# Attention of block 0 with four heads to a matmul: keys dense in 96 partitions, queries apart with zeros

## The diff under test

The keys of a quad's four heads lie dense in 96 partitions (three products, four heads, 8 features), the queries of each head stand in the same partitions with zeros in the places of the other heads, and a 97th partition holds ones (keys) and negated maxima (queries). One matmul of 512 columns gives the transposed scores of four heads; three instead of eight serve a quad. The scores keep their columns and contract over 96 partitions. There are two buffers of these tiles, for batches b and b+2, instead of one place per batch; 15 DMAs fill them instead of 4; GpSimd zeroes the queries' tile once. ScalarE regroups the weights of the projections so that the rotated halves come out in the order of the quads. GpSimd's selects are one to a bank instead of one or two. The tables of turns of all engines are new, in the later stages too; of these the diff shows the DMA queue's.

```diff
-    KS = SPLIT * DH0
-    GROUP = 32
+    GROUP = QUAD * DH0
+    ROWS = SPLIT * GROUP
...
-    stacks = sb("qk_stack", [(B - 1) * GROUP + KS + 1, H0, 2, S], F32R)
-    ones = sb("ones", [H0, S], F32R)
-    v = sb("v_aug", [P, B, T, H0, 32])
+    turned = sb("turned", [P, 4])
+    wqk = sb("wqk", [P, 4, D])
+    apart = sb("q_apart", [ROWS + 1, 2, NQ, QUAD, S], F32R)
+    dense = sb("k_dense", [ROWS + 1, 2, NQ, S], F32R)
+    v = sb("v_aug", [P, 2, T, H0, 32])
...
-                 (rope[:, :, :], I["rope0"], in_rope), (g.x[:, T:2 * T, :], tokens[1], in_x[1]),
+                 (rope[:, :, :].rearrange("p m s -> p (m s)"), I["rope0"].rearrange("(r n) m s -> n r (m s)", n=QUAD), in_rope),
+                 (turned[:, :], I["vec"][:, 0:4].rearrange("(r n) m -> n r m", n=QUAD), in_rope), (g.x[:, T:2 * T, :], tokens[1], in_x[1]),
...
             after(sp, s_hi, b)
             after(sp, s_lo, b)
-            rows = lambda part: stacks[b * GROUP + part * DH0:b * GROUP + (part + 1) * DH0].bitcast(F32)
-            src = lambda first, n: halves[:, first:first + n, :].bitcast(F32)
-            for dst, of in ((rows(1), src(0, 2)), (rows(2), src(2, 2)), (rows(0)[:, :, 0], src(2, 1)), (rows(0)[:, :, 1], src(1, 1))):
-                sp.dma_start(dst, of).then_inc(s_stack, 16)
+            after(sp, s_zero, p)
+            after(sp, s_S, b - 2, 12)
+            after(sp, s_ST, b - 2, 12)
+            for part, (of_q, of_k) in enumerate(((2, 1), (0, 1), (2, 3))):
+                sp.dma_start(dense[part * GROUP:(part + 1) * GROUP, p, :, :].bitcast(F32),
+                             halves[:, of_k, :].bitcast(F32)).then_inc(s_stack, 16)
+                for n in range(QUAD):
+                    at = part * GROUP + n * DH0
+                    sp.dma_start(apart[at:at + DH0, p, :, n, :].bitcast(F32),
+                                 halves[n * GROUP:(n + 1) * GROUP, of_q, :].bitcast(F32)).then_inc(s_stack, 16)
...
-                sp.dma_start(stacks[b * GROUP + KS:b * GROUP + KS + 1, q * QUAD:(q + 1) * QUAD, 0, :].bitcast(F32),
+                sp.dma_start(apart[ROWS:ROWS + 1, p, q, :, :].bitcast(F32),
                              negT[:, q % 2, :].bitcast(F32)).then_inc(s_row[q], 16)
...
-            (load(0), 0, (0,)),
-            (load(1), 0, (1,)),
-            (load(2), 0, (2,)),
-            (load(3), 0, (3,)),
-            (load(4), 0, (4,)),
-            (load(5), 0, (5,)),
-            (load(6), 0, (6,)),
-            (load(7), 0, (7,)),
-            (load(8), 0, (8,)),
-            (ones_rows, 0, (9,)),
-            (stack, 0, (10, 13, 19, 26,)),
-            (load(9), 0, (11,)),
-            (load(10), 0, (12,)),
-            (row(0), 0, (14, 21, 27, 31,)),
-            (row(1), 0, (15, 22, 28, 32,)),
-            (load(11), 0, (16,)),
-            (row(2), 0, (17, 23, 29, 33,)),
-            (load(12), 0, (18,)),
-            (row(3), 0, (20, 24, 30, 34,)),
-            (load_late, 0, (25,)),
+            (load(0), 0, (5,)),
+            (load(1), 0, (4,)),
+            (load(2), 0, (6,)),
+            (load(3), 0, (7,)),
+            (load(4), 0, (12,)),
+            (load(5), 0, (2,)),
+            (load(6), 0, (1,)),
+            (load(7), 0, (3,)),
+            (load(8), 0, (0,)),
+            (load(9), 0, (9,)),
+            (load(10), 0, (8,)),
+            (load(11), 0, (13,)),
+            (stack, 0, (15, 17, 22, 28,)),
+            (row(0), 0, (16, 21, 26, 31,)),
+            (row(1), 0, (19, 24, 27, 32,)),
+            (load(12), 0, (10,)),
+            (row(2), 0, (18, 23, 29, 33,)),
+            (load(13), 0, (11,)),
+            (row(3), 0, (20, 25, 30, 34,)),
+            (load_late, 0, (14,)),
...
         def proj_q(b, p):
             after(pe, s_hT, b)
             if b == 0:
-                pe.wait_ge(in_w, 16)
+                after(pe, s_wqk, 0)
             for j, m in enumerate(("q", "qr")):
-                last = nc.tensor.matmul(projbank[:, j * S:(j + 1) * S], w[:, MAT0[m], :], hT[:, p, :], start=True,
+                last = nc.tensor.matmul(projbank[:, j * S:(j + 1) * S], wqk[:, MAT0[m], :], hT[:, p, :], start=True,
                                         stop=True)
             last.then_inc(s_qk, 1)
...
-                        last = nc.tensor.matmul(bank[:, j * P:(j + 1) * P], queries(b, h, 0, P), keys(b, h, 0, P),
+                        last = nc.tensor.matmul(bank[:, j * P:(j + 1) * P], apart[0:ROWS, p, quad, j, 0:P], dense[0:ROWS, p, quad, 0:P],
                                                 start=False, stop=j == QUAD - 1)
...
-                        h = quad * QUAD + 2 * (k - 1) + j
-                        last = nc.tensor.matmul(bank[:, j * S:(j + 1) * S], queries(b, h, P, S), keys(b, h, 0, S),
+                        last = nc.tensor.matmul(bank[:, j * S:(j + 1) * S], apart[0:ROWS, p, quad, 2 * (k - 1) + j, P:S],
+                                                dense[0:ROWS, p, quad, :],
...
-                heads = [quad * QUAD + j for j in ((0, 1), (2, 3), (0, 1, 2, 3))[k]]
-                first = 0 if k < 2 else 1
-                n = S - first * P
-                for j, h in enumerate(heads):
-                    last = nc.tensor.matmul(bank[:, j * n:(j + 1) * n],
-                                            keys(b, h, first * P, (first + 1) * P, KS + 1), queries(b, h, first * P, S, KS + 1),
-                                            start=True, stop=True)
-                last.then_inc(s_ST, 1)
+                of_keys, of_queries = (slice(t * P, (t + 1) * P) for t in ((0, 0), (0, 1), (1, 1))[k])
+                nc.tensor.matmul(bank[:, :], dense[:, p, quad, of_keys], apart[:, p, quad, :, of_queries],
+                                 start=True, stop=True).then_inc(s_ST, 1)
...
-                    nc.tensor.matmul(out[:, 0:S], v[:, b, 0, h, :],
-                                     probs[:, quad % 2, j // 2, j % 2 * S:(j % 2 + 1) * S], start=True, stop=False)
-                    last = nc.tensor.matmul(out[:, P:S], v[:, b, 1, h, :],
+                    nc.tensor.matmul(out[:, 0:S], v[:, p, 0, h, :],
+                                     probs[:, quad % 2, 0:2, j * P:(j + 1) * P], start=True, stop=False)
+                    last = nc.tensor.matmul(out[:, P:S], v[:, p, 1, h, :],
...
-                    dve.wait_ge(in_rope, 16)
-                    dve.wait_ge(in_vec, 16)
+                    dve.wait_ge(in_rope, 32)
                 for part, name in enumerate(names):
                     nc.vector.scalar_tensor_tensor(rot[:, part, j, :], projbank[:, part * S:(part + 1) * S],
-                                                   col(g.vec, VEC[name]), rope[:, 2 * j + part, :], ALU.add,
+                                                   col(turned, VEC[name]), rope[:, 2 * j + part, :], ALU.add,
...
-                heads = probs[:, quad % 2, k, :].rearrange("p (h t q) -> p h t q", q=P, t=2 if k < 2 else 1)
-                n = heads.shape[1]
-                last = nc.gpsimd.affine_select(heads[:, :, 0, :], heads[:, :, 0, :], [[0, n], [1, P]], ALU.is_ge, 0.0, base=0,
-                                               channel_multiplier=-1)
-                if k < 2:
-                    last = nc.gpsimd.affine_select(heads[:, :, 1, :], heads[:, :, 1, :], [[0, n], [-1, P]], ALU.is_ge, 0.0, base=0,
-                                                   channel_multiplier=1)
-                last.then_inc(s_keep, 1)
+                heads = probs[:, quad % 2, k, :].rearrange("p (n q) -> p n q", n=QUAD)
+                later = -1 if k == 1 else 1
+                nc.gpsimd.affine_select(heads, heads, [[0, QUAD], [later, P]], ALU.is_ge, 0.0, base=0,
+                                        channel_multiplier=-later).then_inc(s_keep, 1)
...
+        def clear(n, p):
+            nc.gpsimd.memset(apart[:, n, :, :, :].bitcast(F32), 0.0).then_inc(s_zero, 1)
...
-        def ones_row(_, p):
-
-            act.wait_ge(in_ident, 16)
-            nc.scalar.activation(ones[:, :], g.ident[0:H0, 0:1].to_broadcast([H0, S]), ACT.Identity, bias=1.0,
-                                 scale=0.0).then_inc(s_ones, 1)
+        def regroup(_, p):
+            act.wait_ge(in_w, 16)
+            nc.scalar.activation(wqk[:, :, :].rearrange("p m (n r) -> p m n r", n=QUAD),
+                                 w[:, 0:4, :].rearrange("p m (r n) -> p m n r", n=QUAD), ACT.Identity).then_inc(s_wqk, 1)
...
-            nc.scalar.activation(v[:, b, :, :, 0:DH0], projbank[:, 0:S].rearrange("p (t h c) -> p t h c", t=T, h=H0),
+            after(act, s_pv, b - 2, NQ)
+            nc.scalar.activation(v[:, p, :, :, 0:DH0], projbank[:, 0:S].rearrange("p (t h c) -> p t h c", t=T, h=H0),
...
```

More of the change, by code:

```diff
@@ L248, in block0_attention @@
     END = B - 1
[L250 to L254, removed]
     def stacked(b):
-        return (b + 1) * 4 * 16
+        return (b + 1) * SPLIT * (1 + QUAD) * 16
     def sync(sp):
@@ L276, in load @@
             return stage
[L278 to L281, removed]
         def load_late(_, p):
```

(147 more changed lines are left out.)

429 lines of the change are left out of this document (157 added, 272 removed).

## The program it belongs to

```python
# x: (32, 256, 128); 16 heads of 8; window 128; B, S, D = x.shape
def proj(W, b):
    y = jnp.einsum('bsd,ed->bse', x, W) + b
    return y.reshape(B, S, H, Dh).transpose(0, 2, 1, 3)
q = apply_rope(proj(Wq, bq)) * Dh ** (-0.5)
k = apply_rope(proj(Wk, bk))
v = proj(Wv, bv)
scores = jnp.einsum('bhqd,bhkd->bhqk', q, k)
idx = jnp.arange(S)
rel = idx[None, :] - idx[:, None]
blocked = (rel > 0) | (rel < -WINDOW)
scores = jnp.where(blocked[None, None], -jnp.inf, scores)
probs = jax.nn.softmax(scores, axis=-1)
out = jnp.einsum('bhqk,bhkd->bhqd', probs, v)
out = out.transpose(0, 2, 1, 3).reshape(B, S, D)
return jnp.einsum('bsd,ed->bse', out, Wo) + bo
```

## Baseline

| | |
|---|---|
| time before, median of two runs | 529.4 us |
| the profiled execution's own time | 526.97 us |
| span of its slowest core, core 4 | 525.2 us, mean granted clock 0.798 |
| span of its fastest core, core 3 | 504.5 us, mean granted clock 0.920 |
| TensorE busy, core 4 | 449.6 us (86%) |
| VectorE, ScalarE, GpSimd busy, core 4 | 270.5, 263.8, 188.7 us |
| granted clock, 60 to 160 us | core 3: 1.00 in every stretch of 10 us; core 4: 0.50 in all but 100 to 110 us (0.84) |
| stretch of 10 us with the largest DMA rate after 130 us and before 230 us | core 3: 180 to 190 us; core 4: 200 to 210 us |
| DMA rate in the first fortieth of the span | 121 GB/s |

### Profiler output for the unedited kernel

The page is one execution under the profiler, slowest core; times in us unless marked ns, Lnnn a source line. Parts: engine busy times, 40 slices in busy tenths (PEclk is TensorE's granted clock), DMA queues, the critical chain, the costliest instruction groups (busy, mean ns, idle before and its releaser), DMA issues. The chain is left out here.

```text
span 525.2 us, 8496 instructions; the slowest of 8 cores (504.5 to 525.2 us)
## 1 busy us (share of the span) xinstructions
PE 449.6 (86%) x2978; PEld 325.2 (62%) x2978; DVE 270.5 (52%) x678; ACT 263.8 (50%) x627; POOL 188.7 (36%) x252
## 2 busy tenths in 40 slices
PE   3529699999999999987843678999999889999995
PEld 2315456655665667675622446778798667777894
DVE  4315223344233432455533899874327989844254
ACT  3102222242342254577642657788745548867662
POOL 0220322151312224234320486744315666723230
PEclk9999555665555565858855699999999979999999
DMA  4245231042000007000000530001101200011001
GB/s 121 32 48 64 37 54 19 2 100 29 0 2 1 0 2 229 2 0 2 0 0 0 167 82 22 1 1 34 31 1 60 72 20 33 2 32 31 1 2 40
DMA packets 15102, 18.10 MB, mean 34 GB/s; under 512 B 3226, under 2 KB 10708, under 8 KB 15060
## 3 DMA queue, kind: packets, MB, share of 16 engines
q1 hardware_dynamic: 15060, 17.56, 15.1%
HBM read 7.46 MB, written 0.52 MB: 15 GB/s over the span
## 5 line engine op out<-in xcount | busy, mean ns | idle before, releaser
L654 DVE TENSOR_REDUCE a_negm<-bank 128x2 fp32r<-128x512 f32 (+1 forms) x48 | 33.1, 691 | 70.2 <-PE bank L408 43.7
L2250 ACT ACTIVATE l_probs<-bank,l_negm,l_rn 128x128 f32<-128x128 f32 x128 | 56.9, 462 | 9.4 <-DVE l_negm L2042 9.2
L736 POOL TENSOR_SCALAR_AFFINE_SELECT a_probs<-a_probs 128x256 f32<-128x256 f32 (+1 forms) x48 | 23.2, 487 | 99.3 <-ACT a_probs L812 99.3
L2167 POOL TENSOR_TENSOR l_probs<-l_probs,l_rec 128x512 f32<-128x512 f32 x32 | 33.6, 1061 | 45.6 <-DVE l_rec L2050 45.6
L812 ACT ACTIVATE a_probs<-bank 128x512 f32<-128x512 f32 x48 | 27.8, 596 | 43.4 <-PE bank L447 43.1
L2151 POOL TENSOR_TENSOR l_qk<-l_ra,l_rb 128x512 f32<-128x512 f32 x32 | 40.8, 1281 | 12.9 <-DVE l_rb L2008 12.4
L447 PE MATMUL bank<-a_qk_stack 25*128 25x256 f32 (+1 forms) x128 | 36.2, 423 | 4.4 <-DMA a_qk_stack<-a_negT 4.4
L1799 PE MATMUL bank<-l_qkT 64*64 64x128 f32 x256 | 36.9, 285 | 0.0
L447 PEld LDWEIGHTS bank<-a_qk_stack 25*128 25x128 f32 x128 | 28.9, 306 | 10.0 <-DMA a_qk_stack<-a_negT 4.8
L1834 PE MATMUL bank<-l_pT,l_ve 128*64 128x64 f32 x256 | 32.6, 228 | 1.1 <-ACT l_oT L2273 1.1
L1724 PE MATMUL bank<-l_wsplit,l_hsplit 128*128 128x512 f32 x96 | 31.2, 442 | 1.8 <-DVE l_rb L2008 1.0
(11 more groups left out here) (271 smaller groups left out, 1114.8 us busy)
## 6 DMA issues: line engine op xcount, KB each, us to landing
a_qk_stack<-a_qk_halves SPq DMA_DIRECT2D x8, 256.0 KB
l_hv<-l_hsplit SPq DMA_DIRECT2D x8, 256.0 KB, 2.4
l_ve<-l_v SPq DMA_DIRECT2D x8, 256.0 KB, 3.2
l_wqkv<-in_wqkv SPq DMA_DIRECT2D x2, 768.0 KB, 4.6
a_qk_stack<-a_qk_halves SPq DMA_DIRECT2D x8, 128.0 KB
l_hs<-l_h SPq DMA_DIRECT2D x8, 128.0 KB, 2.4
l_ve<-l_v SPq DMA_DIRECT2D x8, 128.0 KB, 3.0
l_w<-in_w SPq DMA_DIRECT2D x2, 341.0 KB, 5.1
```

Source lines behind the costliest of these rows:

```text
L654: nc.vector.tensor_reduce(negm[:, p, h:h + n, 0 if k == 0 else 1], sbank[at % 2][:, :].rearrange("p (h k) -> p h k", h=n), axis=AX_X, op=A ...
L736: last = nc.gpsimd.affine_select(heads[:, :, 0, :], heads[:, :, 0, :], [[0, n], [1, P]], ALU.is_ge, 0.0, base=0, channel_multiplier=-1)
L2167: nc.gpsimd.tensor_tensor(probs[:, c, :, :], probs[:, c, :, :], rec[:, p, c, :].unsqueeze(2).to_broadcast([P, PAIRS, P]), ALU.mult).then_i ...
L2250: last = nc.scalar.activation(probs[:, c, k, :], sbank[c % 2][:, k * P:(k + 1) * P], ACT.Exp, bias=negm[:, p, c, k:k + 1], scale=rn[:, p, ...
```

## Timing with the edit

Change in run time: -3.4%.

The changed kernel takes 511.57 us, the median of 11 runs, against 528.0 us for the kernel before in the same series (10 runs): a ratio of 0.9663 with a 95% interval of 0.9626 to 0.9700, 3.4% faster. Ten of the runs reach from 509.2 to 514.4 us; the eleventh took 535.6 us with a lower clock on one die, and the ratio is taken from undisturbed runs alone, so it is not quite that of the medians.

A forecast was written before the change was run, and what follows sets the result against it. It took block 0's attention on the slowest core as bound by a never idle TensorE, its instruction times and clock. Sum: 529.4 - 11 (clock) - 11 (fewer matmuls) + 7 (start) = 514 us, range 494 to 536 us.

The forecast's parts named there:

- The clock's term: Block 0's attention, slowest core: scores over 96 or 97 partitions lift the clock part of the stage; up to 20 us, 11 counted.
- The matmuls' term: Block 0's attention: three 512-column transposed-score matmuls replace eight per group, 1.83 against 2.69 us; 14 us, 11 counted.
- the copies into the stacks: Start: fifteen copies instead of four, but to more partitions; TensorE had waited 9.56 us for the stacks; taken as even.
- The overlap: Block 0's attention: wide rows end two batches' matmuls running together in different partitions of the array; no size of its own.
- way to a slower kernel: Clock stays at 0.50, overlap ends, copies and late weights cost 15 us or more: about 541 us; slower by over 2%: 0.12.
- The start: Before the first projection and scores: later weights cost time, the fifteen copies count as even; 7 us lost.
- Late weights: Start: the projections' weights, fifth load before and now thirteenth, land near 19 us; first projection ran at 10.01 us before.

## Afterwards

### Why the prediction came out near the time, and which steps of it failed

The kernel was forecast at 514 us and took 511.57 us. The direction was right, and so was the main mechanism as far as it went: matmuls over more partitions lift the clock. But the terms of the sum were mis-sized in both directions and others were left out, and that they nearly cancel is largely luck.

**The main cause is the number of partitions that the score matmuls span. It works in two ways: through TensorE's clock, and by shorter matmuls at the same clock.** With the changed kernel's score matmuls narrowed from 96 and 97 partitions to 32 and 33, at the same instructions and columns, the time was 558.25 us. With all partitions spanned and the same numbers computed, two thirds of the rows being zeros, it was 513.7 us. The attention had 13.7 us of full clock in the first and 79.7 us in the second. From the kernel before to the changed one the full clock grew from 30.7 to 75.1 us of the attention, and that stage shrank from 161.6 to 141.8 us (medians of the cores). Without the wide rows the change would have lost: 558.25 us stand against 527.69 us for the kernel before on that chip.

**The clock's term, 11 us out of "up to 20", rested on a false reading, and it took the clock for the only effect of the partitions.** The step said that core 3 held the full clock up to 160 us. The windows showed 1.00 there, but the mask matmul took 0.61 us on that core at 57 us, the low clock's duration: the trace had no clock record yet. Core 3 really had 37.6 us of full clock, core 4 13.7 us, and core 3's attention was 20.0 us shorter. Narrowing the rows measured far more than 11 us: 44.6 us of the kernel and 50.6 us of the stage. Cores of one kernel run the same instructions and differ in their clock; from them, a microsecond at the full clock is worth 0.43 to 0.49 us in the changed arrangement; by that 28 to 32 of the 50.6 us are the clock, an estimate. The rest, some 20 us, stood nowhere in the sum. At the low clock in both kernels, a mask matmul and the two scores behind it took 1.33 us over 24 partitions and 1.08 us over 96.

**The matmuls' term, 0.86 us times 16 groups, 11 us counted, failed.** With eight transposed-score matmuls put back, over the wide rows, the kernel took 513.94 us, 2.4 us more, which is within the scatter of the runs. The durations at the low clock were right, but the term took the stage as bound by TensorE without a gap. After the change it has gaps, 119.91 us busy of 147.60 on the slowest core, and it runs at the full clock for about half of the stage. With the eight matmuls it also held the full clock longer, 81.2 us instead of 75.1.

**New waits, not in the sum, took back half of what TensorE gained in the attention.** On the slowest core its busy time there fell by 45.3 us, from 165.21 to 119.91 us, and its idle time grew by 22.6 us, from 5.1 to 27.7 us. The largest part that can be named is the copies into the stacks. They were taken as even: fifteen instead of four, but to more partitions. TensorE's first wait for them fell from 9.56 to 2.82 us, but the later batches now wait three times, 6.7 us together, where before they never did. So the term was about right in total, but not because nothing changed. The other waits are short and on many steps.

**The overlap was left out of the sum.** It stood only in the way to a slower kernel. In the kernel before, scores of one batch and transposed scores of another ran at the same time in different partitions of the array. Reading all batches' scores from one batch's partitions ended that and cost 4.6 us (ratio 1.0133, 1.0031 to 1.0234). The change gives up the same overlap. How much of the 4.6 us is the overlap itself and how much the clock, which was also lower in that run (23.9 us at the full clock instead of 30.7), is not parted.

**The start, 7 us lost, was about the right size, for a reason that holds only in part.** The first projection came 8.7 us later and the first score 4.1 us later. Late weights were named as the cause. They did land at 18.1 us, near the 19 us forecast, and were the last thing that the first projection waited for. But all else that it needs was then ready only 1.4 us earlier: the conditions, the first load before and now the sixth, landed at 11.85 us and held up VectorE's work on the first tokens. And with the loads in their old order the time was 511.14 us and the first projection still came at 19.5 us, since VectorE's new table measures the second batch before it normalises the first, and waits 10.28 us for its tokens. It is the two orders together, loads and VectorE's table, that set the start.

**Two stages were not in the sum at all.** Block 1, whose code the change doesn't touch, became 5.8 us shorter by its new tables; with the old ones it took 233.9 us instead of 226.9, and the kernel 515.38 us. And the middle, from the last transposed score to block 1, became 8.7 us longer. That gave back part of the attention's gain. It took 83.9 us in the kernel before and 90.9 to 93.7 us in every run with the new tables, with narrow rows too, so it doesn't hang on the partitions; that the new tables are the cause is argued only, as no run put those of the middle back. The four pieces, +4.1, -19.8, +8.7 and -5.8, give -12.8 us, against 13.1 us between the medians of the spans. The slowest core's span fell from 525.2 to 510.0 us.

The prediction's way to a slower kernel was put at 541 us; 529.4 us and the 15 us that it names make 544 us. It needed the clock to stay low, and it did not.

### What to carry to other kernels

If TensorE is busy without a gap and yet at the low clock, look at the shapes: matmuls over a few partitions can be what keeps it there, and they can take longer at the same clock too. Spreading the same columns over more partitions, even with zeros in them, can pay more than saving instructions. Check a recorded clock against the duration of a matmul of known size before anything is derived from it. Before a gain in the clock is priced, compare durations at the same clock, since one change can move both. And when an in-order schedule is rebuilt along with an idea, look at the stages that the idea doesn't touch: here they gave 5.8 us and took 8.7 us, beside 19.8 us from the stage that was meant.

### What the runs showed of the hardware

The number of partitions spanned moved the share of the full clock with TensorE's instructions and columns the same: 13.7 of 188.9 us at 32 and 33 partitions, 79.7 of 138.3 us at 96 and 97. Zeros did not lower it: 75.1 us with the real numbers.

At the same clock, scores behind a mask matmul over 128 partitions took longer when they spanned few partitions. The mask matmul and two scores took 1.33 us at the low clock and 0.82 us at the full one with 32 partitions, 1.08 and 0.63 us with 96.

The full clock did not stay: in the changed kernel the attention still alternates between the two levels, while block 1, with its contractions over 64 and 128 partitions, has a mean granted clock of 0.93 to 0.98 on every core in every kernel here.

Matmuls over different 32-partition parts of the array do run at the same time: two of 256 and four of 128 columns took 1.05 us side by side and 1.47 us in turn, both at the low clock.
